# Windowed attention on eight cores: half a tile copied by VectorE, the bias of V moved behind the output projection, x rounded by GpSimd

**Profiler page.** How to read it: one execution, slowest core, us unless ns; L and a number is a source line. 1 busy time by engine, 2 the same in 40 slices (tenths; PEclk the granted TensorE clock), 3 DMA queues, 4 the chain that set the end, 5 groups by cost and what they waited for, 6 DMA issues and landing times.

```text
span 933.0 us, 43228 instructions; the slowest of 8 cores (923.3 to 933.0 us)
## 1 busy us (share of the span) xinstructions
PE 742.5 (80%) x16556; PEld 596.2 (64%) x16556; DVE 754.0 (81%) x3364; ACT 765.6 (82%) x2977; POOL 639.1 (69%) x1706
## 2 busy tenths in 40 slices
PE   0000078999899999999999999999999999998986
PEld 0000076787777777777777777777777777777764
DVE  5688847888788888888888888888888888888874
ACT  0000038999999999999999999999999999999995
POOL 5150016667677778887877787788787888887773
PEclk9999999999999999999999999999999999999999
DMA  8999914224214231423242323232333233222101
GB/s 242 313 343 324 337 32 135 69 60 138 59 46 133 48 93 46 138 48 89 51 138 49 93 51 117 70 92 49 91 92 91 50 93 94 48 51 71 26 15 47
DMA packets 44589, 97.38 MB, mean 104 GB/s; under 512 B 10208, under 2 KB 29152, under 8 KB 41312
## 3 DMA queue, kind: packets, MB, share of 16 engines
q1 hardware_dynamic: 42528, 94.47, 33.7%
q10 hardware_dynamic: 1856, 0.15, 0.1%
HBM read 52.11 MB, written 8.39 MB: 65 GB/s over the span
## 4 chain that ended last, share of the span: by engine, by line
ACT 70%; DMA 11%; PE 10%; DVE 3%; issue 3%; POOL 1%; SPq 1%; ACTq 0%; DVEq 0%; POOLq 0%
ACT probs L519 39%; ACT pt_sb L526 16%; DMA k_all<-x_image_d 10%; ACT q_all L508 5%; ACT k_all L496 5%; ACT o_parts L536 5%; PE s_bank L390 2%; PE o_bank L435 2%; PE t_bank L407 2%; PE kq_bank L340 2%; DVE q_diag L671 1%; PE y_bank L447 1%; PE v_bank L365 1%; DVE probs L724 1%; POOL probs L625 1%
## 5 line engine op out<-in xcount | busy, mean ns | idle before, releaser
L625 POOL TENSOR_SCALAR probs<-probs,inv_sum 128x144 f32<-128x144 f32 x1024 | 390.2, 397 | 176.3 <-DVE inv_sum L733 169.0
L519 ACT ACTIVATE probs<-probs,minus_max 128x144 f32<-128x144 f32 x1024 | 411.6, 407 | 17.6 <-DVE minus_max L724 15.9
L724 DVE CUSTOM_DVE_ANT_0 probs<-s_bank,bias_all 128x144 f32<-128x144 f32 x1024 | 252.8, 302 | 38.3 <-PE s_bank L390 29.5
L407 PE MATMUL t_bank<-ident,probs 128*128 128x128 f32 x1024 | 204.7, 282 | 57.5 <-ACT pt_sb L526 52.1
L526 ACT ACTIVATE pt_sb<-th_bank 64x256 f32<-64x256 f32 x512 | 191.3, 374 | 6.9 <-PE t_bank L407 2.4
L614 POOL TENSOR_TENSOR q_diag<-q_all,head_mask 128x128 f32<-128x128 f32 x512 | 188.6, 400 | 11.2 <-ACT q_all L508 11.2
L519 ACT ACTIVATION_READ_ACCUMULATOR probs<-probs,minus_max 128x1 f32 x1024 | 195.9, 191 | 0.0
L407 PEld LDWEIGHTS t_bank<-ident,probs 128*128 128x128 f32 x1024 | 116.3, 141 | 123.6 <-POOL probs L625 104.1
L390 PE MATMUL s_bank<-k_all,q_diag 64*32 64x144 f32 x8192 | 187.1, 289 | 5.8 <-DVE minus_max L724 3.8
L740 DVE COPY pt_sb<-t_bank 128x512 f32<-128x512 f32 x256 | 171.8, 671 | 1.9 <-PE t_bank L407 1.9
L733 DVE RECIPROCAL inv_sum<-row_sum 128x2 f32<-128x2 f32 x512 | 83.5, 163 | 76.6 <-ACT probs L519 68.2
(11 more groups left out here) (49 smaller groups left out, 775.1 us busy)
## 6 DMA issues: line engine op xcount, KB each, us to landing
k_all<-x_image_d SPq DMA_DIRECT2D x64, 512.0 KB, 11.2
v_all<-v_stage SPq DMA_DIRECT2D x288, 64.0 KB, 2.1
v_all<-v_all SPq DMA_DIRECT2D x98, 128.0 KB, 2.4
x_band<-x_d SPq DMA_DIRECT2D x9, 1024.0 KB, 5.5
y_strip<-x_own_d SPq DMA_DIRECT2D x8, 1024.0 KB, 5.3
out_d<-y_strip SPq DMA_DIRECT2D x7, 1024.0 KB, 4.7
v_all<-v_all SPq DMA_DIRECT2D x14, 160.0 KB, 2.7
out_d<-y_strip SPq DMA_DIRECT2D x1, 768.0 KB, 3.9
```

The source lines that it names most:

```text
L407: mm = nc.tensor.transpose(keys_first[:, place, r], probs[:, J % 2, pair, r, cb:cb + TILE_CB].rearrange("p c b k -> p (c b k)"), ident[:])
L519: nc.scalar.activation(w, w, ACT.Exp, bias=minus_max[:, J % 2, n:n + 1], scale=-1.0, accum_out=row_sum[:, J % 2, n:n + 1]).then_inc(exp_do ...
L625: nc.gpsimd.tensor_scalar(w, w, inv_sum[:, J % 2, n:n + 1], 1.0, ALU.mult, ALU.mult).then_inc(normed, 1)
L724: nc.vector.tensor_tensor_reduce(out=window(J % 2, i, r), in0=s_bank[r][:, WIN_KEYS * (i % 2):WIN_KEYS * (i % 2 + 1)].rearrange("p (c k) - ...
```

**Timings so far.**

| what | value |
|---|---|
| time, median of 3 | 934.46 us (933.95 to 937.08) |
| profiled execution | 934.98 us, span of the slowest core 933.0 us |
| busy, share of the span | PE 80%, DVE 81%, ACT 82%, POOL 69% |
| chain that ended last, by engine | ACT 70%, DMA 11%, PE 10%, DVE 3%, POOL 1% |
| chain, by line | probs L519 39%, pt_sb L526 16%, k_all <- x_image 10%, o_parts L536 5% |

**Reference program.**

```python
x = x + conv(gn(x))              # gn: groups of 4 channels, mean and variance over all pixels
# conv, by 4x4 blocks:
q, k, v = split(xt @ w_in.T + b_in)                       # 3 x (8 heads x 32)
k, v = neighbourhood_12x12(k), neighbourhood_12x12(v)     # 144 keys for each block, outside blocked
scores = einsum('qd,kd->qk', q, k) / sqrt(32) - (position_bias + blocked)
out = softmax(scores) @ v
out = out @ w_out.T + b_out
```

**Change tried.** Of the two half tiles that ScalarE copies out of `th_bank` for each half of a quad (a "pair" of 0 or 1 in the code), the right half of the second is now copied by VectorE, behind its own full copy. The bias of V is no longer added to O: weights of a softmax sum to one, so it is multiplied by the output weights once, and added to `b_out`; O is then copied and split in one instruction each of 512 columns. The first part of x (times 1/sigma, rounded to float32r) is written by GpSimd for all pieces behind the first four.

```diff
 # TensorE
+            def project_bias():
+                pe.wait_ge(bias_ready, 1)
+                for g in range(HG):
+                    mm = nc.tensor.matmul(th_bank[:, 0:1], w_out[:, g], b_all[:, 2 * HG + g:2 * HG + g + 1],
+                                          start=g == 0, stop=g == HG - 1)
+                mm.then_inc(out_bias_made, 1)
...
             for n in range(AHEAD):
                 project_k(n)
                 project_q(n)
+                if n == 0:
+                    project_bias()
                 project_v(n)
 # ScalarE
             def keep_pt_halves(J, pair):
                 act.wait_ge(t_made, at(J * 2 + pair + 1))
-                for parts, place in ((slice(0, HALF), PT_LEFT[pair]), (slice(HALF, PARTS), PT_RIGHT[pair])):
+                sides = ((slice(0, HALF), PT_LEFT[pair]), (slice(HALF, PARTS), PT_RIGHT[pair]))
+                for parts, place in sides[:2 - pair]:
...
-                for g in range(HG):
-                    ins = nc.scalar.activation(o_parts[:, 0, g], o_bank[:, g * PAIR_TOKENS:(g + 1) * PAIR_TOKENS],
-                                               ACT.Identity, bias=b_all[:, 2 * HG + g:2 * HG + g + 1])
-                ins.then_inc(o_ready, 1)
+                nc.scalar.activation(o_parts[:, 0].rearrange("p g n -> p (g n)"), o_bank[:], ACT.Copy).then_inc(o_ready, 1)
 # GpSimd
+            def round_x(n):
+                b, k = band_and_piece(n)
+                pool.wait_ge(xh_rounded, at(n))
+                pool.wait_ge(x_loaded[b % 2], at(16 * (b // 2 + 1)))
+                pool.wait_ge(v_made, at(n - 1))
+                pool.wait_ge(q_made, at(n - 1))
+                nc.gpsimd.tensor_scalar(xh_parts[:, n % 2, 0], x_band[:, b % 2, k], norm[:, 1:2], None,
+                                        ALU.mult).then_inc(xh_rounded, 1)
...
                 norms(J, 1)
                 n = PIECE_AT.get(J + 1, 0)
+                if n > AHEAD:
+                    round_x(n)
                 if n >= 2 * PIECES:
                     shift_k(n)
 # VectorE
-                nc.vector.tensor_copy(places, t_bank[:].rearrange("p (s c) -> p s c", s=2)).then_inc(pt_dve, 1)
+                ins = nc.vector.tensor_copy(places, t_bank[:].rearrange("p (s c) -> p s c", s=2))
+                if pair == 1:
+                    ins = nc.vector.tensor_copy(pt_sb[HALF:PARTS, pt_place(J, PT_RIGHT[pair])].rearrange("p r h q -> p (r h q)"),
+                                                th_bank[HALF:PARTS, 0:2 * PARTS])
+                ins.then_inc(pt_dve, 1)
...
-                for g in range(HG):
-                    ins = nc.vector.scalar_tensor_tensor(
-                        out=o_parts[:, 1, g], in0=o_bank[:, g * PAIR_TOKENS:(g + 1) * PAIR_TOKENS],
-                        scalar=b_all[:, 2 * HG + g:2 * HG + g + 1], in1=o_parts[:, 0, g],
-                        op0=ALU.add, op1=ALU.subtract)
-                ins.then_inc(o_split, 1)
+                nc.vector.tensor_tensor(o_parts[:, 1].rearrange("p g n -> p (g n)"), o_bank[:],
+                                        o_parts[:, 0].rearrange("p g n -> p (g n)"), ALU.subtract).then_inc(o_split, 1)
...
+                if n == 1:
+                    dve.wait_ge(out_bias_made, 1)
+                    nc.vector.tensor_tensor(b_out[:], b_out[:], th_bank[:, 0:1], ALU.add).then_inc(out_bias_ready, 1)
...
                 if n is not None:
-                    round_x(n)
                     split_x(n)
```

More of the change, by code:

```diff
@@ L154, in build @@
         mean_ready, mean_seen, bias_ready = sem("mean_ready"), sem("mean_seen"), sem("bias_ready")
+        out_bias_made, out_bias_ready = sem("out_bias_made"), sem("out_bias_ready")
         cleared_pool = sem("cleared_pool")
@@ L403, in transposes @@
                 pe.wait_ge(pt_act, at(J * 2 + pair))
+                pe.wait_ge(out_bias_ready, 1)
                 for bank, place, cb in ((t_bank, 0, 0), (th_bank, 0, TILE_CB), (t_bank, 1, 2 * TILE_CB)):
```

**Effect.** Run time went up by 2.8%.

The changed kernel takes 961.18 us (median of 4, 959.63 to 964.82), the kernel before 934.21 us beside it: ratio 1.0285, 95% interval 1.0257 to 1.0314. The profiled execution took 960.0 us, its slowest core spans 958.0 us.

The account below looks back on a forecast made before the run. The prediction took ScalarE as the bound, with TensorE next. Savings of 48 and 15 us relieve ScalarE of about 62 us, of which about 60% arrives: 934 - 38 = 896 us, range 874 to 916.

Parts of the forecast that it names:

- ScalarE sets the pace, and is relieved of 62 us.: Middle stretch: ScalarE busy 235.33 of 240 us; half-tile copies save 48 us, copies of O 15 us, about 62 us.
- ...all on the path.: ScalarE's relief of about 62 us was taken to lie wholly on the path that sets the kernel's time.
- VectorE's sum stays level.: VectorE gains 51 us of half-tile copies, loses 39 us of roundings of x and 18 us of subtractions.
- GpSimd gains some 30 us and has room on average.: GpSimd takes 68 roundings of x, some 30 us by its 409 ns copy of the same width, with room on average.
- With four engines near 95% ... I expect about 60% to arrive.: In-order waits between the four engines eat part of the 62 us; about 60% arrives: 934 - 38 = 896 us.
- The way to the slower side: VectorE's added copy delays each quad's last reciprocal; TensorE's transposes wait 0.4 us more per quad: about 945 us, slower 0.08.

**Why the forecast of 896 us was wrong.**

The main cause of the loss is where GpSimd's rounding of x stands in its list: behind two normalisations and the spreading of Q. So VectorE's split of x (the instruction that writes the rest behind the rounded part), which stands ahead of the next quad's bias additions, waits 0.20 us for it and then runs beside GpSimd's copy of K, at 924 instead of 490 ns. Moving that rounding alone ahead of the first normalisation, with all work as it was, brought the kernel from 961.2 to 934.4 us. That the kernel is not faster even then, and not at 896 us, has a second cause: what ScalarE lost in work it now waits for VectorE. Of the 65 us by which the forecast failed, the early rounding gives back 27; the other 38 are relief of ScalarE that did not arrive.

- **"ScalarE sets the pace, and is relieved of 62 us."** Right in size: its busy time fell from 765.6 to 703.5 us. The half-tile copies cost what was forecast, the copy of O 597 ns in place of some 710.
- **"...all on the path."** This step failed. ScalarE was busy 98% in the middle stretch (400 to 640 us), but it was one of two lists of nearly the same length. From the third pair of exponents of a quad to the next quad's first, VectorE inverts, copies and inverts, in one quad of two (when a piece of x is due) rounds and splits x, and then adds the bias. Where a piece was due, that addition ended 0.04 us before the exponent that needs it, and ScalarE did not idle ahead of it; in the other quad VectorE had some 0.3 us of room. The half tile took 0.38 us from the one list and put 0.43 us into the other. With the half tile on VectorE as the only change, ScalarE waited 19.8 us of 240 for bias additions, and the kernel took 940.2 us, 0.4% more than before and not 48 us less.
- **"VectorE's sum stays level."** The terms that were named held (half tile 428 ns for 400, subtraction 685 ns for 670). The one left out did not: the split of x, unchanged in code, grew from 490 to 924 ns, and VectorE's busy time from 754.0 to 790.9 us. A sum over the kernel was also the wrong measure: with the split placed two bias additions later the quad with a piece fell from 6.34 to 5.70 us with no work removed. The whole kernel gained 13 us from it, as TensorE then waited for the split.
- **"GpSimd gains some 30 us and has room on average."** Mis-sized, and the decisive failure. Its rounding takes 921 ns, not the 409 ns of a copy of the same width, 63 us for 68 pieces. And in the quad with a piece there was room at one place only, the wait for the first reciprocal (1.14 us in the changed kernel); the change put the rounding elsewhere, behind 2.9 us of work, where VectorE waited for it.
- **"With four engines near 95% ... I expect about 60% to arrive."** The four were busy 98, 93, 85 and 80% of the middle stretch, and none of the saving arrived. Taking back one part at a time did not bring the time back either: with the half tile on ScalarE again the changed kernel took 962.7 us, with the rounding on VectorE again 955.7 us. Each left another chain of nearly the same length, and it took a look at where the lists meet.
- **The way to the slower side** (the added copy delays a reciprocal, transposes wait 0.4 us more per quad, 945 us) named the half-tile copy and not the rounding, and took the wrong path: TensorE's wait for the normalised probabilities went from 33.0 to 35.9 us of 240 only, while ScalarE waited for VectorE's bias addition directly, 30.9 us against 1.2 us before.

The bias through the projection made the copy of O and the subtraction cheaper, as forecast, but no run shows a gain from it: added to the half tile on VectorE, without its repeated wait, it took the kernel from 940.2 to 939.1 us and the usual pair of quads from 12.12 to 12.13 us. It also brought a wait ahead of every group of transposes. With the half tile and the rounding on VectorE, leaving that wait out of all but the first group gave 939.1 us instead of 955.7 us; in the changed kernel as it stands, nothing (960.9 us). Two things are open: the kernel with the early rounding and without the repeated wait was not run, and nothing explains the scattered pairs of 12.4 to 14.4 us, most of them in the kernels in which ScalarE copies both halves, before the change too.

**What to carry to other kernels.**

An engine that is 98% busy need not be the only limit: before moving work off it, follow the lists from one of its waits round to the next, and see whether the engine that takes the work stands in the same round. Work for an engine with room goes where that engine waits, and ahead of what is needed from it; room in the average says nothing of the place. When undoing each part of a change alone gives nothing, look for two chains of nearly equal length, and move one without changing the work.

**What the runs showed of the hardware.**

A VectorE instruction can take twice as long beside GpSimd: the split of x, with two inputs in SBUF, took 924 ns where it started 0.09 us into the first of GpSimd's two copies of K, 663 ns with the rounding early, where it mostly started 0.36 us into the second, and 490 ns before the change. VectorE's own rounding of x took 538 ns where it started 0.36 us into the second copy, just ahead of GpSimd's normalisations, and 336 ns where it started 0.26 us into it. The Trainium skill says in "SBUF — State Buffer", section "Who interferes with whom", that a VectorE instruction with two SBUF inputs contends with a GpSimd instruction that reads SBUF. By that rule the split contends with the copies, which read SBUF, and the 924 ns agree; the 490 ns before the change, mostly beside GpSimd's normalisations, which read SBUF too, show that how much is lost depends on how the two starts fall.

GpSimd's multiplication of 128x256 elements into float32r took 921 ns, its float32 copy of that size 396 ns. And a wait on a semaphore that has long been reached is not free on TensorE: with one more of them ahead of the transposes, behind the wait for ScalarE's copy, these began 0.26 us after that copy instead of 0.14 us, and the kernel before became 0.7% slower (1.0036 to 1.0102), though its usual pair of quads grew by 0.02 us only.
